# Prologue of an eight-core Perceiver kernel: the first variance is rooted on ScalarE, VectorE splits the first two contexts, small loads ride with the identity, and the queries are projected first

## The chip, the cores and the metric

One Trainium2 chip; the same program runs on its 8 cores, each with its own share of the work and no exchange between them. A core has five engines with a queue each: TensorE (PE, with its weight loads PEld), VectorE (DVE), ScalarE (ACT), GpSimd (POOL) and SyncE (SP), which here issues the DMAs. The metric is the device time of the slowest core in microseconds (us), as the median of several executions. Cores 0 to 3 are one die, cores 4 to 7 the other.

## The reference

Three layers act on x, 64 batches of 32 tokens with 256 features, in float32:

```
x = x + cross_attention(layernorm(x), ctx, ctx)   # ctx: 64 x 257 x 256, 16 heads of 16
x = x + linear_attention(layernorm(x))            # random features, 16 heads, 64 features each
x = x + block(x)                                  # gated mixture attention, layernorm, feed-forward, layernorm
```

`layernorm` is (x - mean) / sqrt(var + 1e-5) over the 256 features. The change touches only the start of the cross attention. There each batch needs its keys and values (257 context rows through Wk and Wv), and each tile of 128 tokens (4 batches) its normalised rows and queries.

## The kernel before, in words

Each core owns two tiles of 128 tokens, but its cross attention runs over all 16 tiles (64 batches), since a later maximum goes over all keys. All of it is written out by hand: the order on each engine is the order of the code, and semaphores say who waits for whom. `perceive` holds one function for each engine.

Products in float32 are made from a rounded part (`_hi`) and the rest (`_lo`), three matmuls each. So a weight or a context is loaded by DMA, rounded by ACT (`round_ctx`, L539) and its rest taken by a subtraction: for weights on DVE (L897, L900), for contexts on POOL (`split_ctx`, L402). Keys are projected by `project_k` (L1046) into two banks, then rounded on ACT (`round_k`, L552) and split on DVE (`split_k`, L731), before the same bank is written for the next batch. Queries: `turn` transposes the normalised tile on PE (L1010), ACT copies it (`copy_turned`, L510), `project_features` multiplies by Wq (L1024), ACT adds the bias (`copy_q`, L526) and rounds (`round_q`, L547), DVE splits (`split_q`, L727), and POOL spreads both parts over the heads (`spread_q`, L406) with a mask of 4 columns.

The prologue is what runs before the loop over batches. It normalises tile 0: DVE finds the moments (L709, L716), POOL finds 1/sqrt by a guess and three Newton rounds (`refine_rstd`, L377 to L398), DVE applies it (`normalize_x`, L699). It projects the keys of batches 0 and 1, the queries of tile 0, the values of batch 0, and for all 64 batches the value row of the 257th context (L1247). That last product is copied by DVE (L909) and stored to DRAM by SP (L337). Behind this store, on the one queue of SP, stand four loads of value rows, the weights and small arrays of the second layer (18 issues) and from then on every load of a context (L299, a ring of 4) and the gathers of head outputs (L314, four issues a batch).

The loop then goes over the batches: scores (L1072), maximum on DVE (L736), exponential on ACT (L565), transposes (L1080), values (L1059), sums (L1093), with keys projected two batches ahead.

## Time and profile before

| | |
|---|---|
| Median of 3 runs | 677.05 us (675.19 to 677.67) |
| The profiled execution | 674.98 us |
| Its span, slowest core (3) | 673.1 us; all cores 668.5 to 673.1 us |
| Busy share of the span | PE 92%, PEld 83%, DVE 69%, ACT 60%, POOL 54% |
| DMA | 49.85 MB, mean 74 GB/s |

The span runs from a core's first instruction to its last; 1.9 us of the profiled time lie around it. The profiled execution was 2.07 us faster than the median of the three runs. A row of the timeline gives the start in us, the busy time, engine, source line, operation, output<-inputs and how often; in brackets stands how long the engine was idle before, and who ended the wait. A matmul row's end is modelled; starts tell the pace.

### The profile page before, as it was taken

To read this page: it belongs to the slowest core of one execution; us is meant where nothing else is said; L and a number is where in the kernel's file an instruction comes from. 1 tells how busy PE (TensorE), PEld (TensorE's weight loads), DVE (VectorE), ACT (ScalarE), POOL (GpSimd) and SP (SyncE) were. 2 spreads that over 40 slices of the span, in tenths; PEclk is the share of its full clock that TensorE was granted. 3 is DMA by queue.
4 is the path that set the end of the run, shared out by engine and by line. 5 is a ranking of instruction groups with operands and counts; after the bars stand their busy time and mean duration, and the time that the engine had idled before them with its cause. 6 is when DMAs were issued, how large, how long until landed. Compare 5 with 4: busy or idle time off the path is not lost. (4 is left out here: it accounts for less than half of the span.)

```text
span 673.1 us, 23761 instructions; the slowest of 8 cores (668.5 to 673.1 us)
## 1 busy us (share of the span) xinstructions
PE 621.8 (92%) x9729; PEld 558.6 (83%) x9729; DVE 464.1 (69%) x1010; ACT 404.3 (60%) x902; POOL 362.6 (54%) x565
## 2 busy tenths in 40 slices
PE   3979999999999999999999999989787899999996
PEld 2878998989988989989899898977685778888776
DVE  2556766765766656567666675658769998888866
ACT  2667777677676676676767767654552343635451
POOL 5564663663655626447566474525208568686442
PEclk9989999999999999999999999999799899999999
DMA  6252132322322322221121212000047325242000
GB/s 180 47 128 69 45 96 63 82 71 80 85 58 77 94 55 59 50 67 45 51 61 52 61 42 59 13 12 2 2 147 262 109 80 191 90 161 94 2 1 17
DMA packets 42539, 49.85 MB, mean 74 GB/s; under 512 B 24184, under 2 KB 27964, under 8 KB 42432
## 3 DMA queue, kind: packets, MB, share of 16 engines
q1 hardware_dynamic: 42432, 48.33, 24.9%
q8 instruction: 79, 1.29, 0.8%
q14 instruction: 28, 0.23, 0.1%
HBM read 45.94 MB, written 0.33 MB: 69 GB/s over the span
## 5 line engine op out<-in xcount | busy, mean ns | idle before, releaser
L402 POOL TENSOR_TENSOR xa_ctx_lo<-xa_ctx_ring,xa_ctx_hi 128x516 fp32r<-128x516 f32 x64 | 82.4, 1288 | 97.6 <-ACT xa_ctx_hi L539 97.6
L565 ACT ACTIVATE xa_probs<-xa_score,xa_neg_max 128x257 f32<-128x257 f32 x256 | 103.2, 485 | 31.7 <-DVE xa_neg_max L736 31.7
L731 DVE SCALAR_TENSOR_TENSOR xa_kT_lo<-xa_kbank,xa_bk,xa_kT_hi 128x258 fp32r<-128x258 f32 x128 | 61.7, 483 | 52.2 <-ACT xa_kT_hi L552 48.6
L740 DVE COPY xa_probsT<-xa_ptrans 128x512 f32<-128x512 f32 x63 | 43.6, 692 | 73.0 <-PE xa_ptrans L1080 72.6
L1046 PE MATMUL xa_kbank<-xa_ctx_hi,xa_wk_hi 128*128 128x258 f32 x256 | 79.7, 311 | 8.0 <-issue 5.1
L552 ACT ACTIVATE xa_kT_hi<-xa_kbank,xa_bk 128x258 fp32r<-128x258 f32 x128 | 61.6, 484 | 40.7 <-PE xa_kbank L1046 40.1
L736 DVE TENSOR_REDUCE xa_neg_max<-xa_score 128x2 f32<-128x514 f32 x128 | 82.1, 683 | 0.2 <-PE xa_score L1072 0.2
L1080 PE MATMUL xa_ptrans<-ident,xa_probs 128*128 128x128 f32 x508 | 76.2, 272 | 2.3 <-ACT xa_probsT L569 1.6
L1059 PE MATMUL xa_vbank<-xa_wv_hi,xa_ctx_hi 128*128 128x256 f32 x256 | 77.2, 301 | 0.0
L1046 PE MATMUL xa_kbank<-xa_ctx_hi,xa_wk_lo 128*128 128x258 f32 x256 | 73.2, 286 | 0.0
L1046 PE MATMUL xa_kbank<-xa_ctx_lo,xa_wk_hi 128*128 128x258 f32 x256 | 73.0, 285 | 0.0
L1059 PE MATMUL xa_vbank<-xa_wv_hi,xa_ctx_lo 128*128 128x256 f32 x256 | 71.8, 281 | 0.0
L1059 PE MATMUL xa_vbank<-xa_wv_lo,xa_ctx_hi 128*128 128x256 f32 x256 | 71.7, 280 | 0.0
L558 ACT ACTIVATE xa_v<-xa_vbank 128x512 f32<-128x512 f32 x64 | 38.3, 598 | 43.2 <-PE xa_vbank L1059 43.2
L1080 PEld LDWEIGHTS xa_ptrans<-ident,xa_probs 128*128 128x128 f32 x508 | 58.6, 140 | 2.7 <-ACT xa_probsT L569 1.8
L1046 PEld LDWEIGHTS xa_kbank<-xa_ctx_hi,xa_wk_hi 128*128 128x128 f32 x256 | 49.2, 192 | 11.6 <-issue 10.1
L1545 POOL TENSOR_TENSOR mo_gated_o<-mo_o,mo_gate 128x512 f32<-128x512 f32 x32 | 36.6, 1144 | 33.0 <-ACT mo_o L1612 33.0
L1093 PEld LDWEIGHTS xa_vbank<-xa_v,xa_probsT 128*32 128x32 f32 x4096 | 41.3, 110 | 12.0 <-issue 7.9
L427 POOL TENSOR_TENSOR xa_last_part<-xa_v_last_rows,xa_probs 128x68 f32<-128x68 f32 x64 | 20.1, 314 | 57.3 <-issue 47.0
L1093 PE MATMUL xa_vbank<-xa_v,xa_probsT 128*32 128x17 f32 x4096 | 47.4, 186 | 2.4 <-issue 2.2
L1046 PEld LDWEIGHTS xa_kbank<-xa_ctx_lo,xa_wk_hi 128*128 128x128 f32 x256 | 49.6, 194 | 0.0
L1046 PEld LDWEIGHTS xa_kbank<-xa_ctx_hi,xa_wk_lo 128*128 128x128 f32 x256 | 49.3, 192 | 0.0
(373 smaller groups left out, 1811.8 us busy)
## 6 DMA issues: line engine op xcount, KB each, us to landing
xa_ctx_ring<-in_ctxT SPq DMA_DIRECT2D x64, 258.0 KB, 3.0
mo_wv_raw<-in_mo_wv SPq DMA_DIRECT2D x16, 512.0 KB, 4.3
mo_wo_raw<-in_mo_wo SPq DMA_DIRECT2D x16, 512.0 KB, 4.4
xa_o_rows<-xa_o_part SPq DMA_DIRECT2D x248, 8.0 KB, 1.7
xa_v_last_rows<-v_last_dram SPq DMA_DIRECT2D x64, 34.0 KB
mo_wqk_raw<-in_mo_wqk SPq DMA_DIRECT2D x4, 512.0 KB, 5.3
mo_wv_raw<-in_ff_w SPq DMA_DIRECT2D x4, 512.0 KB, 4.0
x<-in_x SPq DMA_DIRECT2D x14, 128.0 KB, 2.6
```

The source lines that it names most:

```text
L402: nc.gpsimd.tensor_tensor(ctx_lo[:, n % CTX_PARTS], ctx_ring[:, n % BPT], ctx_hi[:, n % CTX_PARTS].bitcast(F32), ALU.subtract).then_inc(ct ...
L552: nc.scalar.activation(kT_hi[:, n % 2, c], kbank[c][:, 0:KEY_COLS], ACT.Identity, bias=bk[:, c:c + 1]).then_inc(k_rounded[c], 1)
L558: nc.scalar.activation(v[:, n % 2, :, :, 0:HEAD_DIM], vbank[:, :].rearrange("p (c h d) -> p c h d", c=CH, h=HEADS), ACT.Copy).then_inc(v_c ...
L565: nc.scalar.activation(probs[:, n % 2, gr], score[:, gr, 0:KEYS], ACT.Exp, bias=neg_max[:, gr:gr + 1]).then_inc(probs_ready, 1)
L731: nc.vector.scalar_tensor_tensor(kT_lo[:, n % 2, c], kbank[c][:, 0:KEY_COLS], bk[:, c:c + 1], kT_hi[:, n % 2, c].bitcast(F32), ALU.add, AL ...
L736: nc.vector.tensor_reduce(neg_max[:, 2 * c:2 * c + 2], score[:, 2 * c:2 * c + 2, 0:KEYS], AX_X, ALU.max, negate=True).then_inc(max_ready, 1)
L740: nc.vector.tensor_copy(probsT[:, 1], ptrans[:, :]).then_inc(pT_copied[1], 1)
L1046: ins = nc.tensor.matmul(kbank[c][:, 0:KEY_COLS], w[:, d, feats], part[:, n % CTX_PARTS, d], start=(k == 0), stop=(k == 5))
L1059: ins = nc.tensor.matmul(vbank[:, c * DIM:(c + 1) * DIM], part[:, n % CTX_PARTS, d, keys], w[:, d], start=(k == 0), stop=(k == 5))
L1080: ins = nc.tensor.transpose(area[:, (2 * kc + gr) * P:(2 * kc + gr + 1) * P], probs[:, n % 2, 2 * c + gr, kc * P:(kc + 1) * P], g.ident[:, :])
L1093: ins = nc.tensor.matmul(heads_out[rows, gr], probsT[:, gr // 2, 2 * kc + gr % 2, rows], v[:, n % 2, kc, GROUP_HEADS * gr + j], start=(kc ...
L1545: nc.gpsimd.tensor_tensor(gated_o[:, h % 2].rearrange("p (e d) -> p e d", e=EXPERTS), o[:, h].unsqueeze(1).to_broadcast([P, EXPERTS, MOE_D ...
```

## The change

All edits lie ahead of the loop over batches. (1) The first 1/sqrt: DVE adds epsilon, ACT takes the square root, DVE inverts it and refines it in five small operations; POOL's first `refine_rstd` goes. ACT loads the table with the square root at its start and, ahead of the loop, the one with the exponential. (2) The differences of contexts 0 and 1 are taken by DVE instead of POOL, with a semaphore of their own. (3) The identity, the biases of keys and queries and the head mask become one array of 136 columns, `ident_small`, with one load instead of four; it goes out ahead of context 0. Context 1 goes out ahead of Wv. (4) PE makes ten transposes of the identity as soon as `ident_small` is there, and projects the queries ahead of the keys of batch 0; the last-row product comes behind the keys of batch 1. (5) On ACT and DVE the rounding and splitting of Wv move behind the first queries; the context 2 is rounded between the keys of batches 0 and 1.

```diff
+WARM_TURNS_FIRST = 10
...
-        bq, bq_scaled, bk = sb("xa_bq", [P, CH]), sb("xa_bq_scaled", [P, CH]), sb("xa_bk", [P, CH])
+        bq_scaled = sb("xa_bq_scaled", [P, CH])
+        bk, bq, head_mask = (g.ident_small[:, at:at + n] for at, n in ((P, CH), (P + CH, CH), (P + 2 * CH, GROUP_HEADS)))
...
+        def wait_ctx_split(engine, n):
+
+            if n < FIRST_CTX:
+                engine.wait_ge(first_ctx_split, n + 1)
+            else:
+                engine.wait_ge(ctx_split, n - FIRST_CTX + 1)
...
+            sp.dma_start(g.ident_small[:, :], io["ident_small"]).then_inc(small_loaded, 16)
             load_batch(0)
-            sp.dma_start(g.ident[:, :], io["ident"]).then_inc(q_loaded, 16)
             sp.dma_start(wq[:, :, :], io["xa_wq"]).then_inc(q_loaded, 16)
-            for dst, src in ((bk[:, :], "xa_bk"), (bq[:, :], "xa_bq"), (head_mask[:, :], "head_mask")):
-                sp.dma_start(dst, io[src]).then_inc(q_loaded, 16)
+            load_batch(1)
             sp.dma_start(wv[:, :, :], io["xa_wv"]).then_inc(wv_loaded, 16)
             sp.dma_start(ctx_last[:, :, :], io["ctx_last"]).then_inc(wv_loaded, 16)
-            for n in range(1, BPT):
+            for n in range(2, BPT):
                 load_batch(n)
...
-            refine_rstd(0, slice(0, EARLY), slice(0, 1))
-            split_ctx(0)
-            split_ctx(1)
-            pool.wait_ge(q_loaded, 16 * 5)
+            pool.wait_ge(small_loaded, 16)
...
+            nc.scalar.activation(first_warm[:, 0:1], g.ones[:, 0:1], ACT.Sqrt)
             act.wait_ge(wk_loaded, 16)
             nc.scalar.activation(wk_hi[:, :, :], wk[:, :, :], ACT.Copy).then_inc(w_rounded, 1)
+            act.wait_ge(first_var_ready, 1)
+            nc.scalar.activation(first_root[:, :], var_eps[:, 0:EARLY, 0], ACT.Sqrt).then_inc(first_root_ready, 1)
             round_ctx(0)
+            copy_turned(tile_area[1], xn_turned, 1, xnT, xnT_copied)
             round_ctx(1)
-            copy_turned(tile_area[1], xn_turned, 1, xnT, xnT_copied)
-            act.wait_ge(wv_loaded, 32)
-            nc.scalar.activation(wv_hi[:, :, :], wv[:, :, :], ACT.Copy).then_inc(w_rounded, 1)
-            round_ctx(2)
             act.wait_ge(bq_ready, 1)
             copy_q(0, first_q_area)
             round_q(0)
-            for n in range(2):
-                for c in range(CH):
-                    round_k(n, c)
+            act.wait_ge(wv_loaded, 32)
+            nc.scalar.activation(wv_hi[:, :, :], wv[:, :, :], ACT.Copy).then_inc(w_rounded, 1)
+            for c in range(CH):
+                round_k(0, c)
+            round_ctx(2)
+            for c in range(CH):
+                round_k(1, c)
+            nc.scalar.activation(first_warm[:, 1:2], g.ones[:, 0:1], ACT.Exp)
...
+            def invert_first_root():
+                var, rstd = var_eps[:, 0:EARLY, 0], g.norm_rstd[:, 0:EARLY, 0]
+                dve.wait_ge(first_root_ready, 1)
+                nc.vector.reciprocal(rstd, first_root[:, :]).then_inc(first_step, 1)
+                dve.wait_ge(first_step, 1)
+                nc.vector.tensor_tensor(first_quotient[:, :], var, rstd, ALU.mult).then_inc(first_step, 1)
+                dve.wait_ge(first_step, 2)
+                nc.vector.tensor_tensor(first_quotient[:, :], first_quotient[:, :], first_root[:, :], ALU.add).then_inc(first_step, 1)
+                dve.wait_ge(first_step, 3)
+                nc.vector.tensor_scalar(first_quotient[:, :], first_quotient[:, :], 0.5, None, ALU.mult).then_inc(first_step, 1)
+                dve.wait_ge(first_step, 4)
+                nc.vector.reciprocal(rstd, first_quotient[:, :]).then_inc(first_step, 1)
+                dve.wait_ge(first_step, 5)
+
+            def split_first_ctx(n):
+                dve.wait_ge(ctx_rounded, n + 1)
+                nc.vector.tensor_tensor(ctx_lo[:, n], ctx_ring[:, n], ctx_hi[:, n].bitcast(F32), ALU.subtract).then_inc(first_ctx_split, 1)
...
+            dve.wait_ge(moments_done, 1)
+            nc.vector.tensor_scalar(var_eps[:, 0:EARLY, 0], g.norm_moments[:, 0:EARLY, 0, 1], LN_EPS, None, ALU.add).then_inc(first_var_ready, 1)
             dve.wait_ge(w_rounded, 1)
             nc.vector.tensor_tensor(wk_lo[:, :, :], wk[:, :, :], wk_hi[:, :, :].bitcast(F32), ALU.subtract).then_inc(w_split, 1)
+            invert_first_root()
             normalize_x(0)
+            dve.wait_ge(small_loaded, 16)
+            nc.vector.tensor_scalar(bq_scaled[:, :], bq[:, :], HEAD_DIM ** -0.5, None, ALU.mult).then_inc(bq_ready, 1)
+            for n in range(FIRST_CTX):
+                split_first_ctx(n)
+            split_q(0)
+            for c in range(CH):
+                split_k(0, c)
             dve.wait_ge(w_rounded, 2)
             nc.vector.tensor_tensor(wv_lo[:, :, :], wv[:, :, :], wv_hi[:, :, :].bitcast(F32), ALU.subtract).then_inc(w_split, 1)
-            dve.wait_ge(q_loaded, 16 * 5)
-            nc.vector.tensor_scalar(bq_scaled[:, :], bq[:, :], HEAD_DIM ** -0.5, None, ALU.mult).then_inc(bq_ready, 1)
-            split_q(0)
-            for n in range(2):
-                for c in range(CH):
-                    split_k(n, c)
+            for c in range(CH):
+                split_k(1, c)
...
-            pe.wait_ge(q_loaded, 16 * 5)
+            pe.wait_ge(small_loaded, 16)
+            keep_warm(nc, g, ptrans, WARM_TURNS_FIRST)
             turn(tile_area[1], xn, xn_ready, 1, xn_turned)
+            pe.wait_ge(q_loaded, 16)
+            project_features(first_q_area, wq, xnT, xnT_copied, 1, q_projected)
             pe.wait_ge(w_split, 1)
             project_k(0)
-            project_features(first_q_area, wq, xnT, xnT_copied, 1, q_projected)
+            project_k(1)
             pe.wait_ge(wv_loaded, 32)
             for d in range(CH):
                 ins = nc.tensor.matmul(ptrans[0:BATCH, 0:DIM], ctx_last[:, d], wv[:, d], start=(d == 0), stop=(d == CH - 1))
             ins.then_inc(last_projected, 1)
-            project_k(1)
             pe.wait_ge(w_split, 2)
             pe.wait_ge(q_copied, 1)
             project_v(0)
```

PE at the start of the program; `xn` is the normalised tile, `xnT` its transpose, `kbank` holds keys, `vbank` here the queries. Before:

```order
L1010 MATMUL xa_kbank<-ident,xa_xn 128x128 [waits xa_xn_ready,xa_q_loaded]
L1010 MATMUL xa_kbank<-ident,xa_xn 128x128
L1046 MATMUL xa_kbank<-xa_ctx_hi,xa_wk_hi 128x258 [waits xa_ctx_split,xa_w_split]
...
L1024 MATMUL xa_vbank<-xa_xnT,xa_wq 128x128 [waits xa_xnT_copied]
L1024 MATMUL xa_vbank<-xa_xnT,xa_wq 128x128 x3
L1247 MATMUL xa_ptrans<-xa_wv,xa_ctx_last 64x256 [waits xa_wv_loaded]
...
L1046 MATMUL xa_kbank<-xa_ctx_hi,xa_wk_hi 128x258 [waits xa_k_split0,xa_ctx_split]
```

And now, in the changed kernel:

```order
L36 MATMUL xa_ptrans<-ident_small 128x128 [waits xa_small_loaded]
L36 MATMUL xa_ptrans<-ident_small 128x128 x9
L1048 MATMUL xa_kbank<-ident_small,xa_xn 128x128 [waits xa_xn_ready]
...
L1062 MATMUL xa_vbank<-xa_xnT,xa_wq 128x128 [waits xa_xnT_copied,xa_q_loaded]
L1062 MATMUL xa_vbank<-xa_xnT,xa_wq 128x128 x3
L1084 MATMUL xa_kbank<-xa_ctx_hi,xa_wk_hi 128x258 [waits xa_first_ctx_split,xa_w_split]
...
L1084 MATMUL xa_kbank<-xa_ctx_hi,xa_wk_hi 128x258 [waits xa_k_split0,xa_first_ctx_split]
...
L1288 MATMUL xa_ptrans<-xa_wv,xa_ctx_last 64x256 [waits xa_wv_loaded]
```

The ten transposes are new, the queries (L1024, now L1062) moved ahead of twelve key matmuls, and the last-row product (L1247, now L1288) behind the twelve of batch 1.

ACT behind the rounding of Wk, before and then now:

```order
L539 ACTIVATE xa_ctx_hi<-xa_ctx_ring 128x516 [waits xa_ctx_loaded0]
L539 ACTIVATE xa_ctx_hi<-xa_ctx_ring 128x516 [waits xa_ctx_loaded1]
L510 ACTIVATE xa_xnT<-xa_kbank 128x256 [waits xa_xn_turned]
L617 ACTIVATE xa_wv_hi<-xa_wv 128x512 [waits xa_wv_loaded]
L539 ACTIVATE xa_ctx_hi<-xa_ctx_ring 128x516 [waits xa_ctx_loaded2]
L526 ACTIVATE xa_qT<-xa_vbank,xa_bq_scaled 128x128 [waits xa_q_projected,xa_bq_ready]
```

```order
L623 ACTIVATE xa_first_root<-xa_var_eps 128x2 [waits xa_first_var_ready]
L547 ACTIVATE xa_ctx_hi<-xa_ctx_ring 128x516 [waits xa_ctx_loaded0]
L518 ACTIVATE xa_xnT<-xa_kbank 128x256 [waits xa_xn_turned]
L547 ACTIVATE xa_ctx_hi<-xa_ctx_ring 128x516 [waits xa_ctx_loaded1]
L534 ACTIVATE xa_qT<-xa_vbank,xa_bq_scaled 128x128 [waits xa_q_projected,xa_bq_ready]
L534 ACTIVATE xa_qT<-xa_vbank,xa_bq_scaled 128x128
L555 ACTIVATE xa_q_hi<-xa_qT 128x256 [waits xa_w_split,xa_q_copied]
L631 ACTIVATE xa_wv_hi<-xa_wv 128x512 [waits xa_wv_loaded]
L560 ACTIVATE xa_kT_hi<-xa_kbank,ident_small 128x258 [waits xa_k_projected0]
```

The copy of `xnT` moved ahead of context 1, and Wv behind the queries.

## Rows read from the trace of the kernel before

**Rows 1.** Spans by core: span, mean granted clock of TensorE

```profile
core 3: 673.1 us, clock 0.989
...
die 0 (median of its cores): 669.9 us, clock 0.995
```

**Rows 2.** Timeline of PE, core 3, the prologue: start, busy, what

```profile
11.61 0.66 PE L1010 MATMUL xa_kbank<-ident,xa_xn 128*128 128x128 f32 x2 [11.61 <-DVE xa_xn L699]
11.92 0.56 PE L1046 MATMUL xa_kbank<-xa_ctx_hi,xa_wk_hi 128*128 128x258 f32 x1
...
14.65 1.91 PE L1024 MATMUL xa_vbank<-xa_xnT,xa_wq 128*128 128x128 f32 x8
16.49 1.20 PE L1247 MATMUL xa_ptrans<-xa_wv,xa_ctx_last 128*64 128x256 f32 x4
18.77 0.36 PE L1046 MATMUL xa_kbank<-xa_ctx_hi,xa_wk_hi 128*128 128x258 f32 x1 [1.08 <-DVE xa_kT_lo L731]
...
20.29 0.28 PE L1059 MATMUL xa_vbank<-xa_wv_hi,xa_ctx_hi 128*128 128x256 f32 x1
...
21.80 0.39 PE L1072 MATMUL xa_score<-xa_kT_hi,xa_q_heads_hi 64*128 64x258 f32 x2
```

**Rows 3.** Timeline of SP's queue, core 3

```profile
6.28 1.37 SPq L299 DMA_DIRECT2D xa_ctx_ring<-in_ctxT  x3
...
21.84 0.52 SPq L337 DMA_DIRECT2D v_last_dram<-xa_v_last  x1
...
41.34 0.56 SPq L299 DMA_DIRECT2D xa_ctx_ring<-in_ctxT  x1
```

**Rows 4.** Timelines of ACT and PE, core 3, at 43 us

```profile
43.34 0.64 ACT L539 ACTIVATE xa_ctx_hi<-xa_ctx_ring 128x516 fp32r<-128x516 f32 x1 [1.78 <-DMA xa_ctx_ring<-in_ctxT]
44.46 1.06 PE L1093 MATMUL xa_vbank<-xa_v,xa_probsT 128*32 128x17 f32 x64 [2.20 <-issue]
```

**Rows 5.** By stretch, core 3: busy PE, PEld, DVE, ACT, POOL; PEclk, DMA, GB/s

```profile
46.00:47.00 1.00, 1.00 (x7) 1.00 (x6) 1.00 (x2) 0.00 (x0) 1.00 (x2) 0.50 0.53 137
```

**Rows 6.** Timeline of DVE, core 3, the prologue

```profile
7.09 0.69 DVE L897 TENSOR_TENSOR xa_wk_lo<-xa_wk,xa_wk_hi 128x512 fp32r<-128x512 f32 x1 [1.54 <-ACT xa_wk_hi L612]
10.12 1.34 DVE L699 TENSOR_SCALAR xa_xn<-x,norm_moments,norm_rstd 128x256 f32<-128x256 f32 x1 [2.33 <-POOL norm_rstd L398]
13.64 1.09 DVE L900 TENSOR_TENSOR xa_wv_lo<-xa_wv,xa_wv_hi 128x512 fp32r<-128x512 f32 x1 [2.18 <-ACT xa_wv_hi L617]
...
21.40 0.41 DVE L909 COPY xa_v_last<-xa_ptrans 64x256 f32<-64x256 f32 x1
21.73 0.50 DVE L699 TENSOR_SCALAR xa_xn<-x,norm_moments,norm_rstd 128x256 f32<-128x256 f32 x1
```

**Rows 7.** Timeline of DVE, core 3, the same root's refinement in the last stage

```profile
653.06 0.16 DVE L2090 RECIPROCAL ff_rstd<-ff_root 128x2 f32<-128x2 f32 x1
...
654.05 0.88 DVE L2105 SCALAR_TENSOR_TENSOR ff_y<-ff_centred,ff_rstd,x 128x256 f32<-128x256 f32 x2
```

**Rows 8.** Timeline of POOL, core 3, the prologue

```profile
10.04 1.27 POOL L402 TENSOR_TENSOR xa_ctx_lo<-xa_ctx_ring,xa_ctx_hi 128x516 fp32r<-128x516 f32 x1
...
17.89 1.21 POOL L406 TENSOR_TENSOR xa_q_heads_hi<-xa_q_hi,xa_head_mask 128x512 fp32r<-128x512 f32 x1 [3.70 <-ACT xa_q_hi L547]
```

**Rows 9.** Timeline of ACT, core 3, the prologue

```profile
12.18 0.63 ACT L539 ACTIVATE xa_ctx_hi<-xa_ctx_ring 128x516 fp32r<-128x516 f32 x1 [3.93 <-DMA xa_ctx_ring<-in_ctxT]
12.72 0.37 ACT L510 ACTIVATE xa_xnT<-xa_kbank 128x256 f32<-128x256 f32 x1
...
16.66 0.63 ACT L526 ACTIVATE xa_qT<-xa_vbank,xa_bq_scaled 128x128 f32<-128x128 f32 x2 [2.53 <-PE xa_vbank L1024]
...
17.64 0.83 ACT L552 ACTIVATE xa_kT_hi<-xa_kbank,xa_bk 128x258 fp32r<-128x258 f32 x2
```

**Rows 10.** Timeline of ACT, core 3, a table load

```profile
648.45 1.28 ACT L1665 ACT_TABLE_LOAD   x1
649.75 0.20 ACT L1665 ACTIVATE warm<-ones 128x1 f32<-128x1 f32 x1
```

27 lines of the change are left out of this document (16 added, 11 removed).

## Prediction, made before the changed kernel was timed

> **What bounds the kernel now.** I read the page first: PE is busy for 92% of the span, so in the long loop over batches nothing of this change can help, and what it can give lies where PE still stands. Then the timelines of the five engines over the first 24 us, because every edit lies there. PE does nothing until 11.61, when the first normalised tile arrives, and the first scores start only at 21.80 [rows 2]. The reader should see three waits in between: 11.61 us for the tile, the slow matmuls of the first keys, and 1.08 us ahead of the keys of batch 1, which wait until batch 0 has left the bank.
>
> Then I asked what carries a gain from there to the end. Two chains leave the prologue. One is PE's own, up to the scores at 21.80. The other is SP's queue: at 21.84 it stores the last value rows, and from there it issues loads one behind the other until a context goes out at 41.34 [rows 3]. ACT waits 1.78 us for that context and PE stands for 2.20 us behind it [rows 4]. So between 21.8 and 44.5 us the end is set by SP's chain, and PE has 2.20 us to spare. A gain in PE alone would only lengthen that wait; a gain in the store at 21.84 shortens it, and everything behind moves up. The sum is therefore made for the start of the store, and checked for PE.
>
> After that idle time core 3's granted clock is 0.50 in the stretch from 46 to 47 us [rows 5], the lower of TensorE's two levels, and core 3 is the slowest core, 673.1 us against a median of 669.9 us on its die [rows 1]. A long wait here thus costs its core about 3.2 us once more.
>
> **The change part by part,** on core 3, whose rows these are.
>
> *The tile.* DVE's split of Wk ends at 7.09 + 0.69 = 7.78 as before [rows 6]; the root on ACT is made by then, since the variance is there before Wk is rounded. Then the five small operations, which take 654.05 - 653.06 = 0.99 us in the last stage [rows 7], and the normalisation. Before it took 1.34 us [rows 6] while POOL split context 0, from 10.04 on [rows 8]; the same operation on tile 1 took 0.50 us [rows 6]. POOL now has nothing to do there, so I take 0.50 (1.34 if POOL was not the cause). The tile is ready at 7.78 + 0.99 + 0.03 + 0.50 = 9.3, before at 11.46: 2.15 us earlier.
>
> The Trainium skill, "GPSIMD Engine Reference", section "1. Specifications", says that GpSimd and VectorE share their SBUF interfaces and that VectorE instructions in a two-port mode or with two SBUF inputs contend for them. By that rule the two splits of contexts that DVE takes over also run at their undisturbed length, and the split of Wv again at its disturbed one; the trace agrees, with 1.34 against 0.50 us above and 1.09 us for the split of Wv against 0.69 for that of Wk, alike in size.
>
> *Queries.* Hand-over 0.15, two transposes 0.66, ACT's copy 0.37 [rows 2, 9] and two more hand-overs of about 0.05 put the query matmuls at 10.6. Before, ACT's copy stood behind context 1 (12.18) and PE had the keys in between, so they started at 14.65 [rows 2]. At the old pace they take 16.49 - 14.65 = 1.84, until 12.45. ACT starts 0.17 later and needs 17.64 - 16.66 = 0.98 for bias and rounding [rows 9]: 13.6. Wv follows, at the 0.63 of a context: 14.2. ACT now has context 1 ahead of the queries; it landed before 12.18 with its issue at 6.28 [rows 3, 9], now it is the sixth issue instead of the eleventh, 2.3 us earlier at the queue's pace of 1.37 / 3 = 0.46, so about 9.9, and is wanted at 10.5. It is covered by 0.6 us only, and each microsecond beyond costs one.
>
> *Keys.* DVE splits context 0 at 9.5 for 0.7 us, under the queries on PE; context 1 follows ACT at 11.2. Both are ready before PE wants them (12.45), so this costs nothing; without that cover it would be 0.7. The keys of batch 0 took 14.65 - 11.92 = 2.73 us, those of batch 1 20.29 - 18.77 = 1.52 us [rows 2]. These are TensorE's two levels: 1.2 GHz for the first, 2.4 GHz for the second. PE began at 11.61, ran without a pause and was at the full level by 18.77, with a change of pace inside the row at 16.49. Now the ten transposes begin when `ident_small` has landed. Wk, the load ahead of it, is there by 6.4 (7.09 less its rounding), so I put it at 6.8. Two transposes took 11.92 - 11.61 = 0.31 at the low level, ten take 1.6, until 8.4; then PE has gaps of about 1.0 us ahead of the tile's transposes and 0.5 us behind them. Whether a start with gaps counts like one without is not in the trace. From both sides: full level from the queries on, or not before the end of batch 0's keys. I take the middle, full level from the keys on: 12.45 + 1.52 = 13.97 (15.18 at the low level).
>
> One stage of "ACT rounds, DVE splits" takes (21.40 - 20.29) / 2 = 0.55 each [rows 2, 6]. The first bank is rounded from 14.2 (ACT is late, not PE), split at 15.3; the second comes 0.42 later [rows 9], 15.72. PE's second half of batch 1 starts there and ends 0.76 later, 16.5. From the end of these keys to SP's store it was 21.84 - 20.29 = 1.55 [rows 2, 3]: store at 18.05, before 21.84. **Gain 3.8 us.** At the low level through batch 0's keys the second bank is split at 15.18 + 1.10 = 16.28, the store comes at 18.6, gain 3.2. At the full level from the queries on, 0.85 less is spent on them (12 matmuls in 1.52, so 8 in 1.0): gain 4.7.
>
> *PE's chain.* The last-row product (0.5), the split of Wv ready at 15.72 + 1.09 = 16.8, the values of batch 0 21.80 - 20.29 = 1.51: scores at 18.5, 3.3 earlier. POOL's four spreads, at most 1.21 each [rows 8], from 13.7 on end at 18.55, and the second half of the scores wants the last of them at 18.95. PE gains 0.5 less than SP and has 2.20 to spare, so SP's 3.8 stands.
>
> *The table.* One more load of 1.28 us [rows 10], on ACT between the last keys' rounding (17.1) and the first values (18.5), plus 0.20: 18.6. Hidden within 0.1. The Trainium skill, "ScalarE: Activation LUTs", section "What ACT_TABLE_LOAD costs", adds about 1.38 us of drain to each switch. By that rule ACT would come to the values at 20.0, and PE's chain would be 1.4 later. The trace does not agree: the next ACT instruction starts 649.75 - 648.45 = 1.30 us after the load's start [rows 10].
>
> *The rest.* Fewer small POOL operations, three tiny loads less: nothing waits there, 0. Wv lands perhaps 0.5 us later, wanted at 13.6: covered by over 2 us.
>
> Sum: 674.98 - 3.8 = 671.2 for the profiled execution. That one lies 2.07 us under the median of the runs, so for the median 677.05 - 3.8 = **673.2 us**. A change of this kernel by 0.5% is 3.4 us, about what a measurement can tell from none; the forecast lies just above that.
>
> **The rivals.**
> *A, the low level lasts* through batch 0's keys: gain 3.2, 673.8 us. For it: before, PE had worked from 11.61 without a pause and was still slow at 14.65, and the new start has gaps. Against: the start is nearly 5 us earlier.
> *B, the full level comes with the queries:* gain 4.7, 672.3 us. The reverse holds.
> *C, the wait at 43 us does not move.* If the context issued at 41.34 is late for the transfers and not for the queue, PE arrives 3.3 us earlier and stands 3.3 us longer: 677 us. For it: context loads, gathers and the second layer's weights share the same DMA engines there. Against: SP's rows show one issue behind the other from 21.84, all of them behind the store.
> *D, the table's drain* is real where ACT hands on at once: PE's chain gains 3.3 - 1.4 = 1.9, the spare 2.20 us takes up most of it, and where the wait has shrunk 1.4 is lost: 674.6 us.
> *E, slower.* The place is the wait at 43 us. Its idle time brings the lower clock, at 673.1 - 669.9 = 3.2 us a time. If the retimed start leads to two more such falls on the slowest core, 677.05 - 3.8 + 6.4 = 679.7 us. One more gives 676.4 and no change, so it ends above the time of before from the second on, and by more than 0.5% from the third. For it: core 3 shows one. Against: its die's median clock is 0.995 against its 0.989 [rows 1], and by the sums above the new wait is not longer.
>
> **How the numbers follow.** Forecast 0.49, A 0.14, B 0.13, C 0.13, D 0.06, E 0.05. The forecast's own range is 672.4 to 674.0. The low end is B less the 1.9 us by which the fastest run lay below the median: 670.4. The high end takes in A, D and half of C: 676.4. Faster by over 0.5%: 0.4 of the forecast's share, B and a little of A, 0.54. Slower by over 0.5%: E with a third fall, and what none of the cases names, 0.04. Within 0.5%: the rest, 0.42.
>
> **What would show it.** The profile after should have the first tile's row on DVE at 8.8 with 0.50 us; query matmuls near 10.6 with 1.0 to 1.9 us for eight; batch 0's keys in 1.5 us (2.7 for A); SP's store near 18.0; first scores near 18.5; the value rounding right behind the table; and near 40 us a wait for a context no longer than 2.2 us. I would be wrong if ACT waits for context 1 past 10.5, if the ten transposes end after 9.4, or if SP's later issues keep their times although the store moved.

## The result, and the profile after

The changed kernel takes 672.73 us in the median of five executions (670.11 to 673.13) against 677.05 us before, which is a median of five as well. The ratio is 0.9938, with a 95% interval of 0.9921 to 0.9956, so it is faster by 4.2 us. The profiled execution took 673.13 us, with a span of 671.4 us on core 4. It was the slowest of the five. Timed again on another chip, the ratio was 0.9959 (0.9941 to 0.9977), 2.8 us.

Of the three chips used after the first, two grant most cores a clock of about 0.81 from some moment between 491 and 502 us on, whatever the kernel. There both kernels take about 10 us longer, so times from different chips are compared only as ratios. For the same reason I use a mark that lies ahead of that stretch: ACT's copy of the values of the last batch, near 477 us.

Spans of the cores after, answering to [rows 1]:

```profile
core 2: 671.1 us, clock 0.987
core 3: 669.3 us, clock 0.989
core 4: 671.4 us, clock 0.990
...
die 0 (median of its cores): 669.1 us, clock 0.992
die 1 (median of its cores): 669.2 us, clock 0.993
```

Core 3, the slowest before with 673.1 us, is now at 669.3 us. The slowest core is another one.

PE's timeline after, core 3, answering to [rows 2] (start, busy, what, idle before and its releaser):

```profile
7.22 2.40 PE L36 MATMUL xa_ptrans<-ident_small 128*128 128x128 f32 x10 [7.22 <-DMA ident_small<-in_ident_small]
9.41 0.66 PE L1048 MATMUL xa_kbank<-ident_small,xa_xn 128*128 128x128 f32 x2
10.63 2.05 PE L1062 MATMUL xa_vbank<-xa_xnT,xa_wq 128*128 128x128 f32 x8 [0.56 <-ACT xa_xnT L518]
12.34 0.56 PE L1084 MATMUL xa_kbank<-xa_ctx_hi,xa_wk_hi 128*128 128x258 f32 x1
...
14.63 0.42 PE L1084 MATMUL xa_kbank<-xa_ctx_lo,xa_wk_hi 128*128 128x258 f32 x1
14.85 0.33 PE L1084 MATMUL xa_kbank<-xa_ctx_hi,xa_wk_lo 128*128 128x258 f32 x1
15.41 0.35 PE L1084 MATMUL xa_kbank<-xa_ctx_hi,xa_wk_hi 128*128 128x258 f32 x1 [0.23 <-DVE xa_kT_lo L763]
15.60 0.28 PE L1084 MATMUL xa_kbank<-xa_ctx_lo,xa_wk_hi 128*128 128x258 f32 x1
15.72 0.28 PE L1084 MATMUL xa_kbank<-xa_ctx_hi,xa_wk_lo 128*128 128x258 f32 x1
...
19.81 0.39 PE L1110 MATMUL xa_score<-xa_kT_hi,xa_q_heads_hi 64*128 64x258 f32 x2
```

PE now starts with the tile's transposes at 9.41 instead of 11.61. It is still slow through the queries and batch 0's keys: a start every 0.22 us (14.63 to 14.85) instead of every 0.12 later (15.60 to 15.72). The first scores come at 19.81, before at 21.80.

SP's queue after, core 3, answering to [rows 3]:

```profile
18.75 0.53 SPq L348 DMA_DIRECT2D v_last_dram<-xa_v_last  x1
...
33.56 0.43 SPq L311 DMA_DIRECT2D xa_ctx_ring<-in_ctxT  x1
...
37.00 0.56 SPq L311 DMA_DIRECT2D xa_ctx_ring<-in_ctxT  x1
```

The store is 3.1 us earlier (21.84 before). The load issued before at 41.34 is now issued at 37.00. It is that of context 7; context 6 goes out at 33.56, before at 36.28.

ACT and PE on core 4 after, answering to [rows 4], with its clock from 40 us (the columns of a stretch are its length, then the busy time of PE, PEld, DVE, ACT and POOL; the last three are PEclk, DMA share and GB/s):

```profile
39.30 0.46 PE L1110 MATMUL xa_score<-xa_kT_hi,xa_q_heads_lo 64*128 64x258 f32 x1 [1.81 <-issue]
39.67 0.63 ACT L547 ACTIVATE xa_ctx_hi<-xa_ctx_ring 128x516 fp32r<-128x516 f32 x1 [2.42 <-DMA xa_ctx_ring<-in_ctxT]
40.00:41.00 1.00, 1.00 (x39) 0.78 (x40) 0.99 (x2) 0.57 (x2) 0.72 (x4) 0.50 0.29 49
```

A stop like that of [rows 4] is still there on some cores, 3.7 us earlier on ACT and 5.2 on PE than core 3 had it before, and the lower level still follows, here on core 4. The reader should note the order: PE goes on at 39.30, and ACT gets its context only at 39.67. So PE did not wait for that context.

One core differs. On core 7 the eight query matmuls take 1.13 us: it had the full level about 3 us before any other core.

```profile
10.60 1.13 PE L1062 MATMUL xa_vbank<-xa_xnT,xa_wq 128*128 128x128 f32 x8 [0.57 <-ACT xa_xnT L518]
```

**All eight cores.** The table gives the mean over the eight cores of one profiled execution: the start of SP's store, of the first scores, and of ACT's copy of batch 0's and of the last batch's values. The last column is the ratio of times to the kernel before on the same chip, with its interval.

| Kernel | store | scores | values 0 | last values | ratio |
|---|---|---|---|---|---|
| before | 21.64 | 21.60 | 21.71 | 479.56 | |
| before_again | 21.62 | 21.59 | 21.70 | 481.13 | 1.0003 (0.9992 to 1.0015) |
| changed | 18.49 | 19.52 | 19.63 | 477.42 | 0.9938 (0.9921 to 0.9956) |
| after_again | 18.67 | 19.70 | 19.80 | 477.44 | 0.9959 (0.9941 to 0.9977) |
| undo_root | 20.17 | 21.21 | 21.32 | 478.75 | 1.0000 (0.9964 to 1.0036) |
| undo_order | 19.13 | 19.39 | 19.85 | 477.52 | 0.9938 (0.9916 to 0.9959) |
| no_warm | 17.98 | 19.01 | 19.12 | 476.58 | 0.9940 (0.9924 to 0.9956) |
| loads_late | 18.09 | 19.13 | 19.23 | 480.99 | 1.0013 (0.9998 to 1.0028) |
| store_early | 15.94 | 18.46 | 19.02 | 475.76 | 0.9943 (0.9923 to 0.9962) |
| ctx6_first | 18.19 | 19.24 | 19.35 | 477.52 | 0.9957 (0.9943 to 0.9971) |
| ctx6_proj | 18.52 | 19.55 | 19.66 | 474.97 | 0.9937 (0.9915 to 0.9960) |
| warm_early | 16.90 | 17.96 | 18.07 | 475.70 | 0.9935 (0.9917 to 0.9954) |
| ctx6_proj_warm | 16.81 | 17.80 | 17.91 | 472.84 | 0.9893 (0.9875 to 0.9911) |
| all_four | 14.51 | 16.95 | 17.53 | 472.95 | 0.9867 (0.9849 to 0.9884) |

The store gained 3.15 us in the mean and the scores 2.08. Of the store's gain 2.14 us were left at the last values against the first trace of before, 3.7 us against the second.

### The profile page after: what moved, and what is told of

Read it like the earlier page. It is cut to its first block and busy times, and to the rows that moved or that the text cites. A ratio compares the mean times of both kernels' runs of the same rounds, so it can differ in the third digit from the quotient of the medians.

```text
span 671.4 us, 23772 instructions; the slowest of 8 cores (665.8 to 671.4 us)
## 1 busy us (share of the span) xinstructions
PE 626.6 (93%) x9739; PEld 562.3 (84%) x9739; DVE 465.8 (69%) x1018; ACT 405.2 (60%) x906; POOL 356.9 (53%) x548
## 5 line engine op out<-in xcount | busy, mean ns | idle before, releaser
L413 POOL TENSOR_TENSOR xa_ctx_lo<-xa_ctx_ring,xa_ctx_hi 128x516 fp32r<-128x516 f32 x62 | 80.0, 1290 | 98.8 <-ACT xa_ctx_hi L547 98.8
L763 DVE SCALAR_TENSOR_TENSOR xa_kT_lo<-xa_kbank,ident_small,xa_kT_hi 128x258 fp32r<-128x258 f32 x128 | 61.7, 483 | 50.0 <-ACT xa_kT_hi L560 46.1
L560 ACT ACTIVATE xa_kT_hi<-xa_kbank,ident_small 128x258 fp32r<-128x258 f32 x128 | 61.4, 481 | 40.5 <-PE xa_kbank L1084 39.6
L1118 PE MATMUL xa_ptrans<-ident_small,xa_probs 128*128 128x128 f32 x508 | 76.3, 273 | 0.7 <-DVE xa_lk_lo L800 0.7
L1118 PEld LDWEIGHTS xa_ptrans<-ident_small,xa_probs 128*128 128x128 f32 x508 | 58.7, 140 | 1.1 <-issue 0.8
L417 POOL TENSOR_TENSOR xa_q_heads_hi<-xa_q_hi,ident_small 128x512 fp32r<-128x512 f32 x32 | 33.5, 1046 | 29.9 <-ACT xa_q_hi L555 29.9
```

Source lines behind the costliest of these rows:

```text
L413: nc.gpsimd.tensor_tensor(ctx_lo[:, n % CTX_PARTS], ctx_ring[:, n % BPT], ctx_hi[:, n % CTX_PARTS].bitcast(F32), ALU.subtract).then_inc(ct ...
L560: nc.scalar.activation(kT_hi[:, n % 2, c], kbank[c][:, 0:KEY_COLS], ACT.Identity, bias=bk[:, c:c + 1]).then_inc(k_rounded[c], 1)
L763: nc.vector.scalar_tensor_tensor(kT_lo[:, n % 2, c], kbank[c][:, 0:KEY_COLS], bk[:, c:c + 1], kT_hi[:, n % 2, c].bitcast(F32), ALU.add, AL ...
L1118: ins = nc.tensor.transpose(area[:, (2 * kc + gr) * P:(2 * kc + gr + 1) * P], probs[:, n % 2, 2 * c + gr, kc * P:(kc + 1) * P], g.ident[:, :])
```

## The experiments

The first theory after the result was this. The start of SP's run of loads behind the store carries the gain, because ACT waits later for something that SP loads. The rivals were that PE's own chain carries it, and that the waits go at the transfers' pace.

**What carries the gain: loads_late.**

```diff
+            sp.wait_ge(q_copied, 2)
             sp.dma_start(lk_w[:, :, :], io["la_wk"]).then_inc(lk_loaded, 16)
```

> The changed kernel, but SP holds back the loads of the second layer (and all that it issues behind them) until ACT has copied the queries of tile 1, near 27.1 us instead of 23.0 on core 4: 4.1 us later, about what the change had brought SP. PE's prologue is untouched. Theory (what leaves the prologue and reaches the end is the start of SP's run of loads, because ACT and PE later wait for one of them): the waits near 30 us (the features' weights) and near 39 us (context 6) grow by 4.1 us together, and the gain over the kernel before is gone: about 676.7 us, ratio 0.999. Rival (PE's own chain carries the gain, the waits near 39 us are for the transfers and go at their own pace): no more than 673.5 us, ratio 0.995.

Measured: ratio 1.0013 (0.9998 to 1.0028), the whole gain gone, and last values at 480.99, 3.6 us after the changed kernel. The prologue of PE was no later than in the changed kernel (scores at 19.13 in the mean). The hold was somewhat longer than what the change had brought: the second layer's first load goes out at 27.05 us in the mean of the cores, at 22.95 in the changed kernel and at 26.11 in the kernel before. ACT, PE, and the clock behind them, core 4:

```profile
34.23 0.63 ACT L664 ACTIVATE la_proj_hi<-la_proj 128x512 fp32r<-128x512 f32 x1 [4.74 <-DMA la_proj<-in_la_projT]
34.00:35.00 1.00, 0.00 (x0) 0.00 (x0) 0.00 (x0) 0.78 (x2) 0.00 (x0) 1.00 0.90 246
36.00:37.00 1.00, 1.00 (x11) 1.00 (x12) 0.73 (x2) 0.65 (x2) 1.00 (x2) 0.54 1.09 212
37.00:38.00 1.00, 1.00 (x43) 0.78 (x45) 1.00 (x2) 0.31 (x1) 1.00 (x1) 0.50 0.76 205
```

The reader should see ACT waiting for `la_proj`, the second layer's feature weights, and not for a context. PE stood 3.6 to 5.4 us on every core and then ran at the lower level on every core. So an early PE brings nothing while SP's run of loads is late: the gain needs this run. That the run brings the gain by itself does not follow from it; store_early below asks for that. And the wait that the run sets first is not the one of [rows 4].

**Which waits, and where they sit: ctx6_first and ctx6_proj.** The first issues context 6 ahead of the eight loads of the second layer's weights. The second also moves ACT's rounding and POOL's split of `la_proj` one batch on.

```diff
+            load_batch(BPT + 2)
             for dst, src in g.la_loads(io):
...
-                if n == 1:
+                if n == 2:
                     act.wait_ge(lk_loaded, 16 * (2 + HPC))
...
-                if n == 2:
+                if n == 3:
                     pool.wait_ge(lk_proj_rounded, 1)
```

> The changed kernel, but SP issues context 6 ahead of the eight loads of the second layer's weights, 3.8 us earlier, and no longer behind their 1.0 MB. Theory (context 6 waits in the DMA queues behind those weights: issued at 32.38, wanted near 37, landed at 39.67 on core 4): context 6 goes out at 28.6, lands by 32, and the wait of 1.1 to 2.4 us for it near 39 us is gone on cores 0, 1, 4, 5; cores 2, 3, 6, 7, whose wait is for the features' weights near 31 us, keep it. The slowest core gains less than one such wait: 671.7 us, ratio 0.992. Rival (the backlog of transfers moves to the next context or the gathers): another wait of the same length by 50 us, 672.7, ratio 0.994.

> As ctx6_first, and ACT rounds the features' weights (la_proj) one batch later, POOL splits them one batch later. Theory: both waits of ACT between 29 and 41 us are gone on all cores, PE runs without a stop of over 1 us there and no clock fall follows: each core gains 1.2 to 2.6 us against the changed kernel, and the run to run spread shrinks: 670.5 us, ratio 0.990. Rival (something else near is late by as much, for instance the rows of the last values or DVE): 672.0 or more, ratio 0.993.

Measured: ctx6_first has no wait for context 6 on any core, and no gain: last values at 477.52, as in the changed kernel. Its rival was right that another wait takes the place. Six of its eight cores stop either behind `la_proj` (1.1 to 2.5 us) or at the transposes of a later tile, or at both. The second on core 4, POOL, DVE and PE:

```profile
36.24 1.28 POOL L487 TENSOR_TENSOR la_proj_lo<-la_proj,la_proj_hi 128x512 fp32r<-128x512 f32 x1
...
37.86 0.19 POOL L390 TENSOR_SCALAR xa_half_var<-norm_moments 128x1 f32<-128x1 f32 x1
...
41.74 0.19 POOL L411 TENSOR_TENSOR norm_rstd<-xa_product,norm_rstd 128x1 f32<-128x1 f32 x1
41.97 1.10 DVE L714 TENSOR_SCALAR xa_xn<-x,norm_moments,norm_rstd 128x256 f32<-128x256 f32 x1 [2.57 <-POOL norm_rstd L411]
44.23 0.47 DVE L765 SCALAR_TENSOR_TENSOR xa_kT_lo<-xa_kbank,ident_small,xa_kT_hi 128x258 fp32r<-128x258 f32 x1
44.80 0.41 PE L1050 MATMUL xa_kbank<-ident_small,xa_xn 128*128 128x128 f32 x2 [1.01 <-issue]
```

POOL's Newton steps, 37.86 to 41.93, stand behind its split of `la_proj`. DVE waits 2.57 us for them, so the split of the second half of the keys, which frees the bank for the transposes, ends only at 44.70. PE stands 1.01 us and goes on 0.1 us later. That these steps stand behind the split is the order of the code on POOL; that they stop PE is read from the rows here and tested by the next run. In ctx6_proj POOL makes that split behind the Newton steps. The same rows:

```profile
36.26 0.19 POOL L390 TENSOR_SCALAR xa_half_var<-norm_moments 128x1 f32<-128x1 f32 x1
...
40.36 1.11 DVE L714 TENSOR_SCALAR xa_xn<-x,norm_moments,norm_rstd 128x256 f32<-128x256 f32 x1 [1.33 <-POOL norm_rstd L411]
```

There PE has no stop of 0.6 us or more between 24 and 48 us on any core, no clock fall follows, and the last values come 2.45 us earlier than in the changed kernel, at 474.97. Its ratio, 0.9937, is better than that of ctx6_first by 0.0020, less than the 0.0036 that 2.45 us would be. Both miss the ratios forecast for them (0.992 and 0.990). Those started from 0.9938, and another chip gave 0.9959 for the changed kernel itself. So PE is stopped at three places in a row: by the rounding of `la_proj`, in the stretch in which context 6 is late, and by POOL's Newton steps. With the second taken away, the first or the third stops PE.

**Is the store's place enough by itself: store_early.** PE multiplies the last row right behind batch 0's keys, and DVE copies it ahead of the split of Wv.

```diff
             project_k(0)
-            project_k(1)
             pe.wait_ge(wv_loaded, 32)
...
             ins.then_inc(last_projected, 1)
+            project_k(1)
```

> The changed kernel, but PE multiplies the last context row right behind batch 0's keys, and DVE copies the product ahead of the split of Wv, so SP stores it near 16.4 instead of 18.55; the values of batch 0 come 0.4 later. Theory (SP's run of loads behind the store sets the two waits of ACT near 30 and 39 us): they shrink by up to 2.1 us together, and the last batch's values come 1.2 us earlier than in the changed kernel: ratio 0.992. Rival (PE's own chain sets the end): 0.4 us later, ratio 0.9945.

Measured: store 2.6 us earlier than the changed kernel (15.94), last values 1.7 us earlier (475.76), ratio 0.9943 against 0.9959 for after_again on the same chip. The intervals overlap; the mark decides. The values of batch 0 came 0.6 us earlier instead of 0.4 later, for the split of Wv no longer lay so long beside POOL's spreads. So of the 1.7 us, about 1 came behind the prologue, for a start of SP's run that is 2.6 us earlier. One of its cores tells more. Core 1, ACT and PE:

```profile
36.79 0.63 ACT L547 ACTIVATE xa_ctx_hi<-xa_ctx_ring 128x516 fp32r<-128x516 f32 x1 [1.23 <-DMA xa_ctx_ring<-in_ctxT]
38.65 0.58 PE L1110 MATMUL xa_score<-xa_kT_hi,xa_q_heads_lo 64*128 64x258 f32 x1 [2.85 <-issue]
```

ACT had its context at 36.79. PE stood until 38.65, with nothing recorded that it waited for, in the middle of a group of scores. So PE's stop is not a wait behind ACT.

Core 2 of before_again, whose rows stand further below, has one that starts between 41.8 and 41.9 us (queue, kind, number, MB, share of the 16 engines' time in this 0.1 us):

```profile
q8 instruction: 1, 0.02, 58.3%
```

The 58.3% of 16 times 0.1 us are 0.93 us, so it ends near 42.8, and PE goes on at 44.37.

Over all 14 traces PE stops 32 times for 0.6 us or more in the middle of a group with nothing named. All 32 stops stand ahead of the same instruction of the code (one in the kernel before, one in the kernels built on the changed one, one in no_warm), and PE goes on 1.2 to 1.8 us after a load on q8 has ended. On no core of these kernels does this instruction start sooner than 1.2 us after it, and where the load had ended 1.9 us ahead or more, PE does not stop there. In store_early's core 1 the load ends at 37.12 and PE goes on at 38.65. On core 7 of ctx6_first PE stops like this at 37.0 us, for 0.99 us, although context 6 had landed at 30.8. So what PE misses there are its own next instructions, whose load came late. No run moves this load alone, so this is read from the traces and not tested; nor is it shown what makes the load late. That it comes in the same stretch as the late context speaks for the full DMA queues.

**Parts of the change: undo_root, undo_order, no_warm.** undo_root gives the first root back to POOL's `refine_rstd`. undo_order puts batch 0's keys ahead of the queries on PE, and Wv and context 2 ahead of them on ACT and DVE. no_warm is `WARM_TURNS_FIRST = 0`.

```diff
+            refine_rstd(0, slice(0, EARLY), slice(0, 1))
             pool.wait_ge(small_loaded, 16)
...
-            invert_first_root()
             normalize_x(0)
```

> The changed kernel with the first variance's root taken back to POOL's Newton steps (no roots or table loads on ACT, no five small operations on DVE); order, loads and splits as changed. Theory: in the kernel before the Newton steps ended near 10.0, so the tile is normalised at 10.0 + 0.5 = 10.5 instead of 8.8, and queries, keys, store and scores come 1.7 us later than in the changed kernel: more than half of the 3.2 us at the store was the root's. The end goes with the store: 1.7 us later than the changed kernel, ratio 0.9965. Rival (most of the gain is the queries' place and the merged load, the root hides behind the identity and the ten transposes, which last until 9.3): 1.2 us at the tile and less than 1 us at the end, ratio 0.995.

> The changed kernel with the old order in PE, ACT and DVE: batch 0's keys, then the queries, the last row's product, the keys of batch 1; ACT rounds Wv and context 2 ahead of the queries. Root, loads, splits as changed. Theory (PE is busy either way and the low level lasts longer than both; what the new order buys is that ACT's and POOL's work on the queries, about 1 + 4.3 us, runs beside the keys): queries start near 12.9 instead of 10.4 and the queries' spread ends near 21, first values at 20.9 instead of 19.7 in the mean; the store 1 us later, 19.5; last values 1.2 us later, 478.6. Rival (the order matters only for PE's chain, which waits anyway): store unchanged within 0.3, last values at 477.6.

> The changed kernel without the ten transposes ahead of the first tile. Theory (their end at 9.28 us holds the tile's transposes back by 0.3 us on core 4, and without them TensorE reaches the full level later, during or after batch 1's keys): queries 0.2 us earlier in the mean, but keys of batch 1 slower by up to 1.2 us; store 0.7 us later than in the changed kernel (18.6 in the mean), last batch's values 0.7 us later: 478.1. Rival (they do nothing for the clock): store 0.2 us earlier, last values at 477.2.

Measured: undo_root has the tile at 10.24 instead of 7.9 in the mean, the store 1.5 to 1.7 us later, the last values 1.3 us later (478.75), and a ratio of 1.0000 (0.9964 to 1.0036) against 0.9959 on the same chip. By the ratio the whole gain is gone, by the mark a third to two thirds of it (1.3 us of 3.7 or 2.1); the ratio's interval allows both. About half of the 3.15 us at the store is the root's. DVE's row on core 4:

```profile
10.18 0.41 DVE L709 TENSOR_SCALAR xa_xn<-x,norm_moments,norm_rstd 128x256 f32<-128x256 f32 x1 [2.35 <-POOL norm_rstd L409]
```

It lasts 0.41 us here as well, with POOL free of the contexts' splits: what made it 1.34 before [rows 6] was the work of POOL beside it.

undo_order gives last values at 477.52 and a ratio of 0.9938, the changed kernel's own values. The theory (1.2 us later) fell. The store is 0.5 to 0.6 us later, the scores are not later. In this trace queries first bought nothing at the end. Part of the reason is on PE: core 4 reached the full level with the very first keys, which now follow the tile's transposes without a gap.

```profile
9.10 0.63 PE L1048 MATMUL xa_kbank<-ident_small,xa_xn 128*128 128x128 f32 x2
9.38 0.52 PE L1084 MATMUL xa_kbank<-xa_ctx_hi,xa_wk_hi 128*128 128x258 f32 x1
9.74 0.28 PE L1084 MATMUL xa_kbank<-xa_ctx_lo,xa_wk_hi 128*128 128x258 f32 x1
```

But four of its eight cores were slow through all of batch 0's keys, so this is no rule. On these four the store comes at 19.8 and the last values at 478.0, 1.3 and 0.6 us after the changed kernel's means. So the order is worth something at a like clock, and one trace does not separate the two.

no_warm has the queries 0.5 us earlier, the store 0.5 us earlier (17.98) and the last values 0.8 us earlier (476.58). The theory fell here too: the ten transposes do not bring the full level sooner (the eight queries take 2.06 us without them, 1.93 with them, where core 7 alone makes the difference), and they hold the tile's back. The ratio, 0.9940, does not show the 0.8 us.

**The low level at the start: warm_early.** Twelve plain matmuls of the tile of ones run ahead of the wait for the identity.

```diff
+            for _ in range(12):
+                nc.tensor.matmul(ptrans[:, 0:P], g.ones[:, :], g.ones[:, :], start=True, stop=True)
             pe.wait_ge(small_loaded, 16)
```

> The changed kernel with twelve plain matmuls of the tile of ones ahead of the wait for the identity, so that PE works from about 1.6 us on instead of from 6.9. Theory (the low level through the first keys costs what rival A said; core 7 of the changed kernel, which had the full level from the queries on, had SP's store at about 17.6 instead of 18.55 on core 4, and its first scores 0.8 earlier): all cores have eight query matmuls in about 1.1 us instead of 2.05 and batch 0's keys in 1.5 instead of 2.6, the store at 17.7, and the end 0.8 earlier: 671.9 us, ratio 0.993. Rival (the activity so early makes no difference, or PE pays later for it): level and times as in the changed kernel, 672.7, ratio 0.994.

Measured: PE on core 4:

```profile
1.55 5.30 PE L1279 MATMUL xa_ptrans<-ones 128*128 128x128 f32 x24 [1.55 <-PEq L2308]
7.07 1.31 PE L36 MATMUL xa_ptrans<-ident_small 128*128 128x128 f32 x10 [0.22 <-DMA ident_small<-in_ident_small]
9.03 0.44 PE L1048 MATMUL xa_kbank<-ident_small,xa_xn 128*128 128x128 f32 x2 [0.64 <-DVE xa_xn L712]
10.03 1.13 PE L1062 MATMUL xa_vbank<-xa_xnT,xa_wq 128*128 128x128 f32 x8 [0.56 <-ACT xa_xnT L518]
```

The queries take 1.14 us in the mean of the eight cores instead of 1.93, so PE is at the full level on all. The ten transposes take 1.31 us instead of 2.40. The store comes 1.6 us earlier (16.90), the last values 1.7 us earlier (475.70): twice the 0.8 that was expected from core 7. That is more than the 0.6 us at the store by which rival A differed from the forecast. (The twelve matmuls are recorded as 24.)

**Together: ctx6_proj_warm and all_four.**

> ctx6_proj and warm_early together. Theory (the one takes away the waits behind the prologue, the other shortens the prologue, and the first makes the second reach the end in full): first values at 18.1, as in warm_early, and from there 455.0 us to the last values, as in ctx6_proj: 473.1, which is 4.0 us before the changed kernel and 6.4 before the kernel before: ratio to the kernel before 0.989 to 0.991. Rival (a third wait, 1 us or more, takes the place of the two now that PE comes earlier): 474.5, ratio 0.9925.

> ctx6_proj_warm with the store of the last rows moved up as in store_early. Theory (with context 6 ahead of the weights and the features' weights wanted a batch later, SP's chain no longer sets a wait; what store_early still gives is that the split of Wv on DVE no longer runs beside POOL's spreads, 0.6 us at the first values): first values at 17.3, last values 0.6 us earlier than ctx6_proj_warm, 472.2: ratio to the kernel before 0.988. Rival (0.4 us of copy ahead of the split of Wv comes on top, and SP's chain gives nothing): 473.2, ratio 0.990.

Measured: ctx6_proj_warm has first values at 17.91 and last values at 472.84, 4.6 us before the changed kernel, at a ratio of 0.9893 (0.9875 to 0.9911). With the prologue's 1.7 us and ctx6_proj's 2.45 us, 4.2 were to be had. The theory held. all_four had the store 2.3 us earlier still and the first values 0.4 us earlier, and nothing of it at the end: 472.95, near the rival's 473.2 and not the theory's 472.2. Once nothing waits for SP's run of loads, its start is worth nothing; seen from the other side, in the changed kernel it was worth about 1 us of 2.6. Its ratio of 0.9867 (0.9849 to 0.9884), 667.35 us against 676.14, is from a chip without the low clock at the end; by the mark the two are alike. Either beats both kernels.

**The spread of the kernel before: after_again and before_again.**

> The changed kernel itself once more, as the measure for its neighbours on the same chip. If its gain is one of the program and not of one chip: ratio to the kernel before 0.994, and ACT's copy of the last batch's values (the 64th) at 477.1 us in the mean of the eight cores, 2.4 us before the kernel before (479.5), with the same two kinds of wait between 29 and 40 us. If a part of the 0.6% was luck of the first five executions: ratio 0.996 to 0.997, which is what those 2.4 us are worth.

> The kernel before once more, for a second trace of its eight cores. If the one trace of it is typical: last batch's values at 479.6 us in the mean of the cores, store of the last value rows at 21.6, and waits of ACT near 30 to 34 us (features' weights) and near 42 us (context 6) in each core, as in the first. Rival (the first trace was of an unusually good execution, as its 674.98 us against the median of 677.05 suggests): last values at 481 us or later, which would put the missing microsecond or two of the gain between the kernels into the kernel before.

Measured: the changed kernel repeats its mark within 0.02 us (477.44), at a ratio of 0.9959. The kernel before does not: 481.13 us in the second trace, 479.56 in the first. So the rival was right, the first trace was a good one. PE's stops of 0.6 us or more from 24 to 48 us sum to 1.8 us a core in the first trace and to 2.8 in the second, and the second has three more falls of the clock, which make 0.6 us in the mean of eight cores: together the 1.6 us between them. Core 2 of the second:

```profile
35.07 0.43 SPq L299 DMA_DIRECT2D xa_ctx_ring<-in_ctxT  x1
44.37 1.06 PE L1093 MATMUL xa_vbank<-xa_v,xa_probsT 128*32 128x17 f32 x64 [3.51 <-issue]
44.40 0.64 ACT L539 ACTIVATE xa_ctx_hi<-xa_ctx_ring 128x516 fp32r<-128x516 f32 x1 [4.26 <-DMA xa_ctx_ring<-in_ctxT]
45.00:46.00 1.00, 1.00 (x34) 0.96 (x27) 0.52 (x2) 1.00 (x4) 1.00 (x2) 0.50 0.18 33
```

Context 6 was rounded 9.3 us after its issue. PE stopped for 3.51 us and then ran at the lower level. In this trace four of eight cores fell to it behind the stop near 43 us, in the first trace one; in each trace of the changed kernel one; between 24 and 66 us of ctx6_proj, ctx6_proj_warm, all_four, warm_early, no_warm, undo_root and undo_order none.

## Why the prediction came out, step by step

The forecast was 673.2 us, the time 672.73. The gain was put at 3.8 us, and it is 4.2 on the first chip, 2.8 on another. That the two lie 0.5 us apart is in part luck: several terms missed, and against each other. Of the main step, that PE's gain does not count, that SP's store does, and that what the store gains reaches the end, the first half held: without SP's early run of loads the gain is gone (loads_late). The second half held in part: store_early moved the store alone, and 1 us of 2.6 reached the end. In the changed kernel PE gained 2.1 us and the store 3.15, and the end shows 2.1 or 3.7.

**The tile: right.** Core 3 has its row at 8.91 with 0.41 us, ready at 9.32, forecast 9.3. Queries at 10.63, forecast 10.6.

**The transposes: missed.** Ten were put at 1.6 us from one hand-over of 0.31 for two. They take 2.40, until 9.62 on core 3. That is past the 9.4 that the forecast named as a sign against it. no_warm prices all ten together: 0.5 us at the store.

**The level of the clock: the step that failed.** "Full level from the keys on" was the middle between two bounds. Seven of eight cores were at the low level through most or all of batch 0's keys; core 7 had the full level from the queries, as in rival B. The keys of batch 1 start at 15.41 on core 3. The store gain on core 3 is 3.09 us and 3.15 in the mean: rival A's 3.2, not 3.8. The argument against A, that the start is 5 us earlier, was worth little. In warm_early, where PE works from 1.55 us on, every core is at the full level before the queries. Whether it was the gaps or the start at 6.9 us and not sooner that kept it away here, no run separates.

**PE's chain: missed by 1.2 us.** Forecast 3.3 earlier, measured 2.0 on core 3 and 2.1 in the mean. A part is the clock. The rest is DVE, beside POOL's four spreads. On core 4:

```profile
15.85 1.55 DVE L942 TENSOR_TENSOR xa_wv_lo<-xa_wv,xa_wv_hi 128x512 fp32r<-128x512 f32 x1
...
18.45 1.38 DVE L712 TENSOR_SCALAR xa_xn<-x,norm_moments,norm_rstd 128x256 f32<-128x256 f32 x1
```

The split of Wv takes 1.55 us, not the 1.09 of [rows 6], and 0.69 with POOL idle, as in every core of undo_order. The tile that took 0.50 now takes 1.38. The Trainium skill, "GPSIMD Engine Reference", section "1. Specifications", says that the two engines share their SBUF interfaces and that VectorE instructions with two SBUF inputs, as this split is one, contend there; the trace agrees, with 1.55 us against 0.69. Core 3 shows the other side of it:

```profile
16.13 0.68 DVE L942 TENSOR_TENSOR xa_wv_lo<-xa_wv,xa_wv_hi 128x512 fp32r<-128x512 f32 x1
16.18 1.53 POOL L417 TENSOR_TENSOR xa_q_heads_hi<-xa_q_hi,ident_small 128x512 fp32r<-128x512 f32 x1
```

Here DVE started 0.05 us ahead of POOL's spread and kept its 0.68 us, and the spread took 1.53 instead of 1.04. On core 4 POOL's spread had started at 15.81, 0.04 us ahead of DVE. In both it is the later one that pays. I had moved the work of the contexts off POOL and counted the relief at `xn`, but not that the queries, now earlier, put POOL's spreads over Wv.

**The table: right.** The load is hidden, and no drain shows. Core 3:

```profile
17.79 1.28 ACT L637 ACT_TABLE_LOAD   x1
19.09 0.20 ACT L637 ACTIVATE xa_first_warm<-ones 128x1 f32<-128x1 f32 x1
19.92 0.60 ACT L566 ACTIVATE xa_v<-xa_vbank 128x512 f32<-128x512 f32 x1 [0.63 <-PE xa_vbank L1097]
```

The next instruction starts 1.30 us after the load's start, and then ACT waits 0.63 us for PE. Rival D is out.

**Which load, and who waits: misread.** The prediction said that ACT's wait at 43.34 was for the context issued at 41.34, and that PE stood 2.20 us behind ACT. Counting ACT's seven rounds against SP's issues shows that it was context 6, issued at 36.28, 7.1 us before it was rounded and behind 1.0 MB of weights. It was late for the transfers. That is the half of rival C that was true. Its other half, that the wait would then not move, was wrong: all these transfers start with SP's run, and so move with the store. PE did not stand behind ACT at all. In [rows 4] it goes on 0.5 us after ACT has rounded its context (43.98 to 44.46), which looks like cause and effect; in the changed kernel it goes on ahead of ACT (39.30 and 39.67), and in store_early 1.86 us after ACT's start. What fits all of them is the load of PE's instructions: on core 3 before it ends at 42.86, and PE goes on 1.60 us later. And [rows 4] was one wait of three: on four of the eight cores before, PE had stood 0.6 to 1.6 us near 34 us because ACT waited for `la_proj`, and POOL's Newton steps stand behind.

The wait for context 6 was to be no longer than 2.2 us. Core 3 has none of 1 us or more, and core 4 has 2.42.

**The price of a clock fall: too high.** 3.2 us was the distance of core 3 from its die. A fall is about 3.4 us at a granted clock of 0.5 (39.5 to 42.9 on core 4 of the changed kernel), so it costs about 1.7. The rest of core 3's distance lies in its stops between 24 and 48 us, 3.8 us in sum against 1.5 in the mean of the other seven.

**From the store to the end.** 3.15 us at the store became 2.1 at the last values against the first trace of before, and 3.7 against the second. From the first values to the last it takes 457.9 and 459.4 us in the two traces of before, 457.8 and 457.6 in the two of the changed kernel. So against the first trace all of the gain lies in the prologue, where PE's 2.1 us are, and the earlier loads only kept the waits behind it from growing; against the second 1.6 us more came behind it. Where the time is more than the mean of the cores, it is the slowest core. Over the executions of before_again its span lies 2.6 us above the mean of the eight (673.95 and 671.37), over those of the changed kernel 1.9 (670.36 and 668.42). These are different chips, so the 0.7 us are only a sign. In the two traces of the kernel before one and four cores fell to the lower level, in the two of the changed one core each, and the maximum of eight feels each fall; two traces of each are few. That the forecast of 673.2 lay so near is luck in this part: the store gave 0.65 us less than forecast, and this gave something back.

## What to carry to other kernels

Ask which queue carries a gain out of a prologue, and test it from both sides, by holding that queue back alone and by moving it ahead alone. Here the early start of the busiest engine was worth nothing while the loads were late, and an earlier start of the loads alone brought 1 us of 2.6. When a stop is read as a wait, look whether the engine goes on before or after what it is said to wait for, on every core, and whether its own instructions were there. When a wait for a load is read, count the loads and the uses to find out which load it is, and look for the next two waits, for taking away one alone gave nothing. TensorE's low level at the start cost 1.6 us, and idle work from 1.55 us on, on data that is in place anyway, took it back, where ten transposes that had to wait for a load did not.
